# Feature interaction of a recommendation model: who empties the pair banks, and where the second tile's transposes stand

### What is the reference?

```python
e = jnp.stack([tbl_0[ids[:, 0]], ..., tbl_26[ids[:, 26]]], axis=1)      # 2048 x 27 x 128
xactions = jnp.einsum('bfd,bgd->bfg', e, e)
z = xactions[:, _TRIL_I, _TRIL_J]                                       # 2048 x 351
h = jnp.concatenate([z, dense_ctx], axis=1)
h = jnp.maximum(h @ W_top1 + b_top1, 0.0)                               # 512
h = jnp.maximum(h @ W_top2 + b_top2, 0.0)                               # 256
y = h @ W_top3
```

### What was edited?

In the six middle groups (1 to 6) the two transposed fills of the second tile that followed bank 1 move ahead of it, behind the two that stood there. In the same groups VectorE copies nothing out of the pair banks: banks 0, 1 and 3, so far shared by halves, go to ScalarE alone, as bank 2 already did. The first and the last group stay as they were.

```diff
         if g < LAST:
-            steps += layer1 + [("pairs", g, 0)] + cold[1][:2] + [("layer2", b, 0)]
-            steps += [("pairs", g, 1)] + cold[1][2:] + [("layer2", b, 1)]
+            steps += layer1 + [("pairs", g, 0)] + cold[1] + [("layer2", b, 0)]
+            steps += [("pairs", g, 1), ("layer2", b, 1)]
         else:
...
     else:
-        shares = {"dve": (2, 2, 0, 2), "act": (2, 2, STRIPS, 2)}
+        shares = {"dve": (0, 0, 0, 0), "act": (STRIPS, STRIPS, STRIPS, STRIPS)}
```

### Where does the old version spend its time?

How to read it: one execution, slowest core, us unless ns; L and a number is a source line. 1 busy time by engine, 2 the same in 40 slices (tenths; PEclk the granted TensorE clock), 3 DMA queues, 4 the chain that set the end, 5 groups by cost and what they waited for, 6 DMA issues and landing times.

```text
span 563.9 us, 15153 instructions
## 1 busy us (share of the span) xinstructions
PE 409.1 (73%) x6322; PEld 367.3 (65%) x6322; DVE 273.9 (49%) x1061; ACT 227.7 (40%) x494; POOL 263.2 (47%) x285
## 2 busy tenths in 40 slices
PE   2611938428958977777958989589867879579997
PEld 2511827428747965677837978479746878479986
DVE  4602957524524843455614764248523565147650
ACT  3120703155433525343433634335343434337582
POOL 6774473735453364515555064533645055550031
PEclk9955758777968989789787889689897898789999
DMA  8822521403212141112311042121411132110000
GB/s 282 267 73 84 150 67 58 126 26 89 76 41 51 26 116 50 42 36 60 92 57 39 23 105 69 40 52 26 116 53 43 30 85 67 40 39 5 9 8 6
DMA packets 20739, 38.39 MB, mean 68 GB/s; under 512 B 7072, under 2 KB 9696, under 8 KB 20672
## 3 DMA queue, kind: packets, MB, share of 16 engines
q0 software_dynamic: 8864, 17.25, 12.0%
q1 hardware_dynamic: 10688, 18.86, 10.7%
q10 hardware_dynamic: 1120, 1.32, 0.8%
HBM read 36.53 MB, written 0.01 MB: 65 GB/s over the span
## 4 chain that ended last, share of the span: by engine, by line
PE 68%; issue 20%; another core or an unknown queue 5%; ACT 3%; DMA 2%; SPq 1%; DVE 1%; ACTq 0%; DVEq 0%
PE fill_ps L515 18%; PE fill_ps L516 17%; PE pair_ps L531 12%; PE mlp_ps L544 7%; PE fill_ps L498 6%; PE mlp_ps L562 5%; DMA hot_ids<-ids_hot_d 1%; ACT et L651 1%; ACT work L413 1%; PE mlp_ps L515 1%; SPq L372 1%; PE mlp_ps L516 1%; ACT et L639 1%; DMA work<-tbl_d 1%
## 5 line engine op out<-in xcount | busy, mean ns | idle before, releaser
L476 POOL DMA_INDIRECT rows<-tbl_d,ids_sb x262 | 254.8, 972 | 247.5 <-PE fill_ps L498 164.0
L770 DVE TENSOR_SCALAR one_hot<-hot_ids 128x256 fp32r<-128x256 f32 x770 | 179.0, 297 | 165.6 <-remote 103.3
L515 PE MATMUL fill_ps<-one_hot,table_hi 128*128 128x256 f32 x738 | 207.4, 313 | 38.8 <-issue 25.3
L516 PE MATMUL fill_ps<-one_hot,table_lo 128*128 128x256 f32 x738 | 202.4, 307 | 22.7 <-issue 22.7
L515 PEld LDWEIGHTS fill_ps<-one_hot,table_hi 128*128 128x128 f32 x738 | 159.1, 216 | 42.0 <-issue 40.3
L516 PEld LDWEIGHTS fill_ps<-one_hot,table_lo 128*128 128x128 f32 x738 | 159.2, 216 | 27.3 <-issue 27.1
L531 PE MATMUL pair_ps<-et 128*26 128x26 f32 x4096 | 69.7, 200 | 84.7 <-issue 68.3
L413 ACT COPY work<-pair_ps 26x112 f32<-26x112 f32 (+1 forms) x276 | 65.5, 237 | 143.5 <-PE pair_ps L531 140.6
L531 PEld LDWEIGHTS pair_ps<-et 128*26 128x26 f32 x4096 | 54.2, 113 | 103.0 <-issue 84.1
L651 ACT COPY et<-fill_ps 128x512 f32<-128x512 f32 (+1 forms) x44 | 48.5, 1142 | 138.9 <-remote 103.1
L413 DVE COPY work<-pair_ps 26x112 f32<-26x112 f32 (+1 forms) x172 | 44.4, 258 | 88.9 <-PE pair_ps L531 86.6
(11 more groups left out here) (41 smaller groups left out, 110.5 us busy)
## 6 DMA issues: line engine op xcount, KB each, us to landing
hot_ids<-ids_hot_d SPq DMA_DIRECT2D x39, 256.0 KB
rows<-tbl_d,ids_sb POOLq DMA_INDIRECT x262
work<-tbl_d SPq DMA_DIRECT2D x5, 640.0 KB
work<-tbl_d SPq DMA_DIRECT2D x4, 512.0 KB
w_sb<-w_d ACTq DMA_DIRECT2D x5, 256.0 KB
hot_ids<-ids_hot_d SPq DMA_DIRECT2D x7, 128.0 KB
w_sb<-tbl_d SPq DMA_DIRECT2D x1, 640.0 KB
w_sb<-tbl_d SPq DMA_DIRECT2D x1, 512.0 KB
```

The lines of the kernel that those rows point to most:

```text
L476: nc.gpsimd.indirect_dma_start(out=rows[:, t, c, :], out_offset=None, in_=tables[f], in_offset=bass.IndirectOffsetOnAxis(ap=ids_sb[:, tile ...
L515: nc.tensor.matmul(to, table_hi[:, CHUNK_AT[k] + c, :], hot, start=(c == 0), stop=False)
L516: last = nc.tensor.matmul(to, table_lo[:, CHUNK_AT[k] + c, :], hot, start=False, stop=(c == CHUNKS_OF[k] - 1))
L770: last = nc.vector.tensor_scalar(one_hot[:, (first + c - c0) % ONE_HOT_RING, :], ids, float(c), None, ALU.is_equal)
```

### How long did it take before?

| | before |
|---|---|
| time, median of 3 runs | 566.46 us (565.36 to 568.38) |
| profiled execution: time, span | 565.9 us, 563.9 us |
| TensorE matmul busy | 409.1 us (73%) |
| VectorE busy | 273.9 us (49%) |
| GpSimd busy | 263.2 us (47%) |
| ScalarE busy | 227.7 us (40%) |
| mean granted TensorE clock | 0.846 of full speed |
| chain of waits: TensorE, "issue" | 68%, 20% of the span |

### Faster or slower?

Slower: a run takes 6.2% more time than it did.

The kernel takes 601.43 us (median of 10 runs, 598.92 to 603.98) against 566.43 us of the kernel before on the same chip: a ratio of 1.0623, 95% interval 1.0593 to 1.0653. It is slower by about 35 us.

A forecast was written before the change was run, and what follows sets the result against it. The prediction took TensorE, busy or short of instructions, to bound the middle groups. Net +3.7 us per group from the banks and +1.0 us from ScalarE gave 6 x 4.7 = 28 us, so 594 us, between 578 and 606.

The forecast's parts named there:

- VectorE's 2 us of copying per bank saves nothing.: Middle groups: ScalarE and VectorE have idle time, so taking 2 us of copying per bank off VectorE saves nothing by itself.
- The gathers starve TensorE's instruction stream.: Banks 1 and 2: GpSimd's gather bursts starve TensorE of instructions; matmuls run freely 1.63 and 1.62 us after the bursts end.
- Bank 1 ends 9.7 us later per group.: Middle groups: sixteen gathers run to about 304.2 us, so bank 1 ends near 306.5 us instead of 296.8.
- the trickle: Bank 1 under the gathers: after 43 matmuls at once, some 3.6 per us, too few to finish its 128 before the burst ends.
- 2 us of transposes and bank 2's stall of 3.7 us are given back.: After bank 1: two transposed fills (2 us) and bank 2's stall (3.7 us) fall away, net about +3.7 us per group.
- ScalarE's longer copy of bank 3 delays the lookups by 1.0 us per group, 6 us in all.: Bank 3's copies grow from 1.99 to about 4 us; TensorE waits for the second fill behind them, about +1.0 us per group.
- the two early fills: Fills behind bank 3's copies on ScalarE, forecast to end near 324.4 instead of 322.39 us; TensorE needs the second moved.
- Bank 1's longer copy meets no waiting matmul.: Bank 1's copy on ScalarE: though longer, it keeps no matmul waiting.

### Why was the prediction right in direction and size, and where a term was off?

Forecast: 594 us, between 578 and 606, slower; measured: 601.43 against 566.43 us. The main cause of the loss is that the new order merges two bursts of eight row gathers on GpSimd into one of sixteen, and that bank 1 of each middle group can't be issued at its pace while a burst runs: it comes 24.3 us after bank 0 where it came 13.0 us after it before. Shown by four runs: the order alone costs 5.7% (ratio 1.0573), the copies alone 0.5% (1.0047); with the new order and the new copies, but the second eight gathers held back until bank 1 is formed, the kernel is back at the time of before (0.9991); with the second tile's gathers left out it takes 483.69 us and bank 1 doesn't stall at all.

- *VectorE's 2 us of copying per bank saves nothing.* Right: VectorE's busy time fell from 273.9 to 233.7 us and the copies alone made the kernel slower by 0.5%.
- *The gathers starve TensorE's instruction stream.* Right as far as gathers and stalls go: same stream on TensorE, stalls moved with the burst in one run and vanished without it in another. That it is instructions that are short is not shown: the profile names no releaser, and what speaks for it is that bank 1 sends off 39 to 43 matmuls at full pace before it slows. Against a late block of instructions speaks the queue that by its count carries TensorE's (50 packets of 16.4 KB for 12,644 matmuls and weight loads). In the kernel after it moves no packet in the last 5.8 us and more before bank 1's last matmuls start, in any of the six middle groups: if it is theirs, what they need has come in by then, and still they start only after the gathers.
- *Bank 1 ends 9.7 us later per group.* Low: it is 11.2 us (67.4 / 6). This is the term that was off. I had the trickle stay at 3.6 matmuls per us and the rest go 1.6 us after the last gather. In the trace 25 matmuls pass between 301.86 and 309.24 us, 3.4 per us, but only 13 between 310.45 and 319.83 us, 1.4 per us; and the rest goes 2.9 us after the burst's end (318.14 to 321.04). In all six groups it is 2.85 to 2.93 us, where after a burst of eight it was 1.63 to 1.68. Why the trickle slows and the end comes later in the longer burst isn't shown.
- *2 us of transposes and bank 2's stall of 3.7 us are given back.* About right, partly by luck: 29.3 / 6 = 4.9 us between banks 1 and 2, where 5.7 was forecast, and another 1.2 us (7.4 / 6) between banks 2 and 3, for which the forecast had no term, 6.1 in all. The net is +5.1 us per group where 3.7 was forecast; the forecast's own terms, 9.7 less 2 and 3.7, make 4.0.
- *ScalarE's longer copy of bank 3 delays the lookups by 1.0 us per group, 6 us in all.* The mechanism is there, the size is too large: TensorE's waits for the two early fills come to 2.7 + 1.5 = 4.2 us, and the copies alone cost 2.5 us.
- *Bank 1's longer copy meets no waiting matmul.* Right: no wait of a pair matmul for a copy shows among TensorE's waits.

So the sum came out 7 us low. About 8 us are missing for the stall (6 x 1.4), some 3 are too many for ScalarE, and it is luck that these partly cancel. The rest, 2 us or so, isn't traced to a term; the two profiled executions differ by 2.4 us already at their first copy, which the change doesn't touch.

The Trainium skill says of this (Runtime: NRT & Kernel Launch, section "Instruction fetch mechanics") that instructions come in blocks of 16 KiB, 256 instructions, through a DMA queue of the engine's own, and that the cost of crossing a 16 KiB boundary is "mostly hidden". The trace agrees with the first: of the two queues that the profile lists as instructions, the larger moves 50 packets in 0.82 MB, 16.4 KB each, and 6,322 matmuls and 6,322 weight loads over 50 are 253 instructions to a packet. Where no gathers run it agrees with the second too: bank 1 is about a packet's worth, 128 matmuls and 128 weight loads, and with the second tile's gathers left out it runs through in 1.27 us. Under the gathers "issue" ahead of the pair matmuls comes to 103.1 us of the span, but no run shows that this is the cost of fetching blocks.

### What carries over to other kernels?

Where TensorE sends off many tiny matmuls, an engine that the chain of waits doesn't name can still stop it: look at what GpSimd's gathers do during the "issue" gaps, and count from the end of the burst to the end of the gap. A transpose or copy that frees a buffer is also the start of the transfer behind it, so before moving it ask what that transfer will then run beside. If the order is wanted, hold the transfer back with a wait on work that must go first; here one wait took the loss from 6.2% to nothing (ratio 1.0623 without it, 0.9991 with it).

### What did the runs show of the hardware that was not expected?

- The stall doesn't come with busy DMA engines. From 302.0 to 319.6 us of the kernel after, one stretch of bank 1's stall, TensorE is busy 3.57 of 17.60 us while the DMA engines are busy 21% of the time and move 54 GB/s (the table of stretches: length; busy us and instructions of PE, PEld, DVE, ACT, POOL; granted clock; DMA share; GB/s):

```profile
298.40:302.00 3.60, 3.33 (x62) 2.74 (x61) 0.00 (x0) 3.44 (x14) 2.81 (x3) 1.00 0.17 46
302.00:319.60 17.60, 3.57 (x37) 2.01 (x34) 0.00 (x0) 4.03 (x5) 12.30 (x13) 0.59 0.21 54
319.60:332.00 12.40, 11.16 (x235) 10.11 (x235) 4.12 (x18) 5.03 (x21) 0.00 (x0) 0.75 0.06 15
```

  Which part of a gather does it, its descriptors, its many small packets or GpSimd's work on them, was not tried and stays open.
- Through the clock the change costs little: the mean granted clock falls from 1.00 to 0.59 of full speed in that stretch, near the lower of its two levels, while TensorE is mostly idle, and the layer-2 matmuls after bank 1 take 3.78 us for the eight that took 1.89 before it. Before the change they took 3.29, so only half a microsecond of this is new. Between banks 2 and 3 of the same group the change gives some back: the granted clock there is 1.00 (331.1 to 337.0 us) where it was 0.72 after bank 2's stall (311.0 to 318.0 us), and TensorE is busy 5.36 us with 165 matmuls where it was 7.00 us with 166.
- Longer matmuls aren't held up in the same way: in the kernel before, layer-2 matmuls and lookups follow each other without a gap from 298.50 to 305.6 us, the lookups at 0.12 us each, while the second burst runs from 298.12 to 307.83 us. The pair matmuls right behind them stall.
- How much a kernel can lose this way: without 96 of the 262 gathers the time falls from 601 to 484 us in one run, although GpSimd was idle for more than half of the span and the DMA queue of the gathers held 11.4% of the engines' time. Part of the gain goes with the clock: its mean is 0.89 there and 0.81 with all gathers, and TensorE is busy 372.4 us instead of 409.5.
